# Two-layer graph kernel: fewer padding products, plain fp32 u products for the first pair, a new order

### Which function is being tuned?

```python
Xw = x @ Wv0 + bv0;  sj, si = Xw @ aw[:d], Xw @ aw[d:]
e = leaky_relu(sj[None, :] + si[:, None] + ab, 0.2)
t = adj * exp(e);  t = t / (t.sum(-1) + 1e-12)
H = x @ Wk0[0] + bk0[0] + t @ x @ Wk0[1] + bk0[1] + t @ t @ x @ Wk0[2] + bk0[2]
x1 = layernorm(x + relu(H))
q, k, v = x1 @ Wq1.T + bq1, x1 @ Wk1.T + bk1, x1 @ Wv1.T + bv1
w = adj * exp(q @ k.T);  w = w / w.sum(-1)
out = layernorm(x1 + w @ v)
```

### What does the change do?

Of the eight padding products that ran between the score weights and z, two are left, and they run ahead of the score weights. Wv0t is loaded first and the columns second. The score weights come before the score bias; bq.bk leaves the score bias, writes to another PSUM bank, becomes a call of its own behind z of graph 1, and its copy moves to `attention_columns`. The x part of u of graphs 0 and 1 is formed from the raw fp32 operands, so it no longer waits for their low parts, and x of graph 0 and 1 has its low part waited for in H instead. The lists of four engines have a new order; those of GpSimd, ScalarE and VectorE are cut here.

```diff
@@ -36,7 +36,7 @@
 VS_COLS = V_COLS + N
 REPEAT = 64
 LAST = GRAPHS - PG
-WARM_UP, WARM_UP_LATER = 6, 8
+WARM_UP, WARM_UP_LATER = 6, 2
 BIAS_ROWS = 35
 
 
@@ -182,7 +182,7 @@
         s_bias = xg_bank[:, 0:2 * REPEAT].rearrange("p (k n) -> p k n", n=2)
         m_setup = vo_banks[:, :, 0:D + 2]
         u_setup = vo_banks[:, 0, D + 2:D + 2 + C]
-        c_setup = xg_bank[:, 2 * REPEAT:2 * REPEAT + 1]
+        c_setup = vo_banks[:, 1, D + 2:D + 3]
 
         ld_w = [sem(f"ld_w{n}") for n in range(3)]
         ld_cols, ld_wv0t, ld_wq, ld_wk, ld_v, ld_bv, ld_bias = (
@@ -250,8 +251,8 @@
                 sp.dma_start(adjt_in[:, p], adjt[p]).then_inc(adjt_loaded[p], 16)
 
 
+            sp.dma_start(wv0t_raw[:], Wv0t).then_inc(ld_wv0t, 16)
             sp.dma_start(cols[:], columns).then_inc(ld_cols, 16)
-            sp.dma_start(wv0t_raw[:], Wv0t).then_inc(ld_wv0t, 16)
             load_w(2)
             for g in range(PG):
                 sp.dma_start(xt_in[:, 0, g], xt[0, :, g]).then_inc(first_xt_loaded[g], 16)
@@ -360,11 +361,11 @@
                                         ALU.pow).then_inc(rstd2_set, 1)
 
 
-            low_x(1); low_w(0); low_first_x(1); rstd1_(0); low_x(3); rstd1_(1); w(1); rstd1_(2); low_wt(0)
-            x1_bv_(0); low_wt(1); x1_bv_(1); low_v_weights(1); x1_bv_(2); x1_bv_(3); x1_bv_(4); x1_bv_(5)
...
+            low_w(0); low_x(1); low_first_x(1); rstd1_(0); low_x(3); rstd1_(1); x1_bv_(0); x1_bv_(1)
+            x1_bv_(2); x1_bv_(3); low_v_weights(1); w(1); rstd1_(2); low_wt(0); low_wt(1); x1_bv_(4)
+            x1_bv_(5); rstd2_(0); rstd2_(1); rstd1_(3); low_wt(2); w(3); w(4); x1_bv_(6); x1_bv_(7)
...
 
         @block.scalar
         def _(act):
@@ -501,17 +502,17 @@
                                      scale=rstd2[:, p, i:i + 1]).then_inc(y_out_set[g], 1)
 
 
-            high_w(2); high_w(1); high_x(1); high_first_x(0); high_first_x(1); leaky_(0); e(0); high_z(0)
-            high_z(1); high_w(0); high_z(2); high_z(3); t_rows_(0); high_t(0); leaky_(1); e(1); high_u(0)
-            t_rows_(1); high_u(1); h_bias(0); high_t(1); high_x(2); h_bias(1); high_m(); high_u(2)
...
+            high_first_x(0); high_z(0); high_w(2); high_w(1); high_x(1); high_z(1); leaky_(0); e(0)
+            high_z(2); high_z(3); high_w(0); t_rows_(0); high_t(0); leaky_(1); e(1); high_first_x(1)
+            high_u(0); high_u(1); high_m(); h_bias(0); high_x(2); t_rows_(1); h_bias(1); high_t(1)
+            high_u(2); high_u(3); h_bias(2); h_bias(3); high_z(4); high_z(5); high_x(3); high_v_weights(0)
...
             high_g(1); x1_(5); high_u(6); high_u(7); h_bias(6); h_bias(7); high_x1t(2); high_g(2)
             y_out_(4)
 
         @block.vector
@@ -536,7 +537,6 @@
                 dve.wait_ge(s_bias_mm, 1)
                 ab, bv_aw = cols[:, 0, 5:6], s_bias[:, 0]
                 nc.vector.tensor_scalar(s_const[:, 0:1], bv_aw[:, 0:1], ab, None, ALU.add)
-                nc.vector.tensor_copy(c_const[:], c_setup)
                 nc.vector.tensor_copy(s_const[:, 1:2], bv_aw[:, 1:2]).then_inc(s_const_set, 1)
 
             def low_first_x(g):
@@ -568,7 +568,9 @@
 
                 dve.wait_ge(ld_v, 16)
                 dve.wait_ge(m_hi_set, 1)
+                dve.wait_ge(c_mm, 1)
                 nc.vector.tensor_copy(u_col[:], u_setup[:, 0:C])
+                nc.vector.tensor_copy(c_const[:], c_setup)
                 nc.vector.tensor_copy(v_raw[:, :, D:D + 1], m_setup[:, :, D + 1:D + 2]).then_inc(m_cols_set, 1)
 
             def low_v_weights(r):
@@ -775,26 +777,26 @@
                                         ALU.subtract, ALU.mult).then_inc(y_out_set[g], 1)
 
 
-            score_columns(); low_w(2); score_constants(); s_columns(0); s_columns(1); low_w(1)
-            low_first_x(0); s_columns(2); s_columns(3); alpha_(0); row_sum_eps_(0); row_inv_(0); low_z(0)
-            low_z(1); low_z(2); low_z(3); low_t(0); split_biases(); alpha_(1); row_sum_eps_(1); row_inv_(1)
-            low_u(0); low_u(1); low_t(1); low_x(2); y1_(0); stats1_(0); attention_columns(); y1_(1)
-            stats1_(1); low_u(2); mean1(0); mean1(1); var1(0); low_u(3); low_m(); s_columns(4); s_columns(5)
...
+            score_columns(); score_constants(); s_columns(0); low_first_x(0); low_z(0); s_columns(1)
+            s_columns(2); low_w(2); low_w(1); s_columns(3); alpha_(0); row_sum_eps_(0); row_inv_(0)
+            low_z(1); low_z(2); low_z(3); low_t(0); split_biases(); low_u(0); low_u(1); alpha_(1)
+            row_sum_eps_(1); row_inv_(1); low_x(2); attention_columns(); y1_(0); low_t(1); stats1_(0)
+            mean1(0); y1_(1); stats1_(1); low_u(2); mean1(1); var1(0); low_u(3); s_columns(4); s_columns(5)
...
 
         @block.tensor
         def _(pe):
@@ -844,11 +846,16 @@
 
                 pe.wait_ge(ld_cols, 16)
                 for o in range(C):
-                    mm(s_bias, cols[:, o, 2:3].to_broadcast([128, 128]), aw[o], start=(o == 0), stop=(o == C - 1))
+                    last = mm(s_bias, cols[:, o, 2:3].to_broadcast([128, 128]), aw[o], start=(o == 0), stop=(o == C - 1))
+                last.then_inc(s_bias_mm, 1)
+
+            def c_product():
+
+                pe.wait_ge(ld_cols, 16)
                 for o in range(C):
                     last = mm(c_setup, cols[:, o, 3:4].to_broadcast([128, 128]), cols[:, o, 4:5],
                               start=(o == 0), stop=(o == C - 1))
-                last.then_inc(s_bias_mm, 1)
+                last.then_inc(c_mm, 1)
 
             def m_products():
 
@@ -907,11 +914,14 @@
 
             def u_x(g):
 
-                if g == 0:
-                    pe.wait_ge(w_lo_set[1], 1)
+                pe.wait_ge(z_lo_set, g + 1)
                 if g < PG:
-                    pe.wait_ge(first_xt_lo_set[g], 1)
-                pe.wait_ge(z_lo_set, g + 1)
+                    pe.wait_ge(ld_w[1], 16)
+                    pe.wait_ge(first_xt_loaded[g], 16)
+                    for c in range(C):
+                        mm(u_of(g), xt_in[:, 0, g, c], wk0_raw[:, 1, c], start=(c == 0), stop=False, skip_group_check=True)
+                    return
+                pe.wait_ge(w_lo_set[1], 1)
                 if g >= PG:
                     pe.wait_ge(xt_lo_set[g // PG], 1)
                 split_product(u_of(g), xt_of(g), weights(D, 2 * D), True, False)
@@ -934,6 +944,8 @@
 
                 if g == 0:
                     pe.wait_ge(w_lo_set[0], 1)
+                if g < PG:
+                    pe.wait_ge(first_xt_lo_set[g], 1)
                 pe.wait_ge(h_bias_set, g + 1)
                 split_product(h_of(g), xt_of(g), weights(0, D), False, False)
 
@@ -1012,14 +1024,14 @@
                               [(v_hi[:, p, i], v_lo[:, p, i])], True, True).then_inc(o_mm, 1)
 
 
-            score_bias(); score_weights(); warm_up_later(); z_(0); z_(1); z_(2); spread_s(0); z_(3)
-            m_products(); t_transposes(0); spread_s(1); u_x(0); u_x(1); u(0); u(1); u_x(2); bias_product()
-            t_transposes(1); u_x(3); h_x(0); h(0); h_x(1); h(1); u(2); u(3); z_(4); z_(5); h_x(2); h_x(3)
-            h(2); x1_transposes(0); spread_s(2); h(3); z_(6); z_(7); g_(0); t_transposes(2); u_x(4); u_x(5)
-            u(4); u(5); spread_s(3); x1_transposes(1); vs(0); vs(1); h_x(4); h(4); h_x(5); h(5)
-            t_transposes(3); g_(1); u_x(6); u(6); u_x(7); u(7); o(0); o(1); x1_transposes(2); h_x(6); h_x(7)
-            h(6); h(7); g_(2); vs(2); vs(3); vs(4); x1_transposes(3); o(2); vs(5); last_g(0); last_g(1)
-            o(3); o(4); o(5); vs(6); vs(7); den_mm(6); o(6); den_mm(7); o(7)
+            warm_up_later(); score_weights(); score_bias(); z_(0); z_(1); c_product(); u_x(0); spread_s(0)
+            z_(2); z_(3); m_products(); t_transposes(0); spread_s(1); u_x(1); u(0); u(1); u_x(2)
+            bias_product(); u_x(3); h_x(0); h(0); t_transposes(1); h_x(1); h(1); u(2); u(3); z_(4); z_(5)
+            h_x(2); h(2); spread_s(2); x1_transposes(0); h_x(3); h(3); z_(6); g_(0); u_x(4); t_transposes(2)
+            z_(7); u_x(5); u(4); u(5); spread_s(3); x1_transposes(1); vs(0); vs(1); h_x(4); h(4); h_x(5)
+            h(5); t_transposes(3); g_(1); u_x(6); u(6); u_x(7); u(7); o(0); o(1); x1_transposes(2); h_x(6)
+            h_x(7); h(6); h(7); g_(2); vs(2); vs(3); vs(4); x1_transposes(3); o(2); vs(5); last_g(0)
+            last_g(1); o(3); o(4); o(5); vs(6); vs(7); den_mm(6); o(6); den_mm(7); o(7)
 
 
 def kernel(**inputs):
```

More of the change, by code:

```diff
@@ L225, in two_layer_graph_kernel @@
             sem(n) for n in ("x1t_mm", "x1t_hi_set", "x1t_lo_set", "g_mm", "g_hi_set", "g_lo_set"))
+        c_mm = sem("c_mm")
         e_c_set, last_g_mm, last_g_hi_set = (sem(n) for n in ("e_c_set", "last_g_mm", "last_g_hi_set"))
@@ L360, in rstd2_ @@
                                         ALU.pow).then_inc(rstd2_set, 1)
-            low_x(1); low_w(0); low_first_x(1); rstd1_(0); low_x(3); rstd1_(1); w(1); rstd1_(2); low_wt(0)
-            x1_bv_(0); low_wt(1); x1_bv_(1); low_v_weights(1); x1_bv_(2); x1_bv_(3); x1_bv_(4); x1_bv_(5)
```

(42 more changed lines are left out.)

### What does the profiler show before the change?

How to read it: one execution, slowest core, us unless ns; L and a number is a source line. 1 busy time by engine, 2 the same in 40 slices (tenths; PEclk the granted TensorE clock), 3 DMA queues, 4 the chain that set the end, 5 groups by cost and what they waited for, 6 DMA issues and landing times.

```text
span 65.6 us, 1277 instructions; the slowest of 8 cores (64.0 to 65.6 us)
## 1 busy us (share of the span) xinstructions
PE 58.3 (89%) x385; PEld 52.1 (79%) x385; DVE 47.3 (72%) x193; ACT 37.2 (57%) x108; POOL 25.2 (38%) x46
## 2 busy tenths in 40 slices
PE   4998999999999999999999999999999999984000
PEld 1498638889999999999999999999998898951000
DVE  2100006779595799999897879999999799988950
ACT  0000297299759547994689957780067883474500
POOL 6000000707400004800600204999796992377340
PEclk9999999999999999999999999999999999999995
DMA  0789999999996000000000000000000000005353
GB/s 0 25 213 284 214 270 324 279 317 318 352 329 212 16 0 5 5 0 0 0 0 10 0 0 0 0 0 0 0 0 0 10 0 5 0 0 179 137 197 126
DMA packets 5328, 6.28 MB, mean 96 GB/s; under 512 B 679, under 2 KB 3914, under 8 KB 5322
## 3 DMA queue, kind: packets, MB, share of 16 engines
q1 hardware_dynamic: 5322, 6.20, 32.5%
HBM read 5.15 MB, written 1.05 MB: 95 GB/s over the span
## 4 chain that ended last, share of the span: by engine, by line
PE 80%; DMA 6%; DVE 4%; POOL 2%; issue 1%; ACT 1%; POOLq 1%; SPq 1%; DVEq 0%
PE layer L807 37%; PE vo_banks L807 9%; PE xg_bank L807 8%; DMA wv0t_raw<-in_Wv0t 6%; PE layer L880 5%; PE layer L822 4%; PE sp_bank L839 3%; PE vo_banks L860 3%; PE xg_bank L957 2%; PE sp_bank L905 1%; DVE y L743 1%; DVE stats L750 1%; PE vo_banks L865 1%; PE sp_bank L807 1%; PE sp_bank L898 1%
## 5 line engine op out<-in xcount | busy, mean ns | idle before, releaser
L807 PE MATMUL layer<-w_hi,xt_hi 128*128 128x256 f32 (+1 forms) x40 | 11.7, 293 | 0.0
L807 PE MATMUL layer<-w_hi,xt_lo 128*128 128x256 f32 (+1 forms) x40 | 11.3, 283 | 0.0
L807 PE MATMUL layer<-w_lo,xt_hi 128*128 128x256 f32 (+1 forms) x40 | 11.3, 282 | 0.0
L340 POOL TENSOR_TENSOR rstd<-var_eps,minus_half 128x2 f32<-128x2 f32 x4 | 3.2, 812 | 14.4 <-DVE var_eps L663 14.4
L807 PEld LDWEIGHTS layer<-w_hi,xt_hi 128*128 128x128 f32 x40 | 7.6, 189 | 0.2
L807 PEld LDWEIGHTS layer<-w_lo,xt_hi 128*128 128x128 f32 x40 | 7.6, 189 | 0.0
L807 PEld LDWEIGHTS layer<-w_hi,xt_lo 128*128 128x128 f32 x40 | 7.6, 189 | 0.0
L319 POOL TENSOR_TENSOR xt_lo<-xt_in,xt_hi 128x512 fp32r<-128x512 f32 x2 | 2.7, 1348 | 10.4 <-ACT xt_hi L394 10.4
L822 PE MATMUL layer<-ones_bf 128*128 128x512 bf16 x14 | 5.6, 569 | 0.9 <-DVE ones_bf L519 0.9
L335 POOL TENSOR_TENSOR x_in<-x,bv_all 128x256 f32<-128x256 f32 x8 | 5.8, 737 | 0.0
L382 ACT ACT_TABLE_LOAD x1 | 1.3, 1283 | 7.8 <-DVE w_raw L532 7.8
(11 more groups left out here) (173 smaller groups left out, 189.4 us busy)
## 6 DMA issues: line engine op xcount, KB each, us to landing
x_in<-in_x SPq DMA_DIRECT2D x4, 256.0 KB, 7.6
out<-y SPq DMA_DIRECT2D x8, 128.0 KB, 1.8
wk_raw<-in_Wk SPq DMA_DIRECT2D x3, 256.0 KB, 6.8
xt_in<-in_xt SPq DMA_DIRECT2D x3, 256.0 KB, 7.4
adj_in<-in_adj SPq DMA_DIRECT2D x4, 128.0 KB, 7.0
adjt_in<-in_adjt SPq DMA_DIRECT2D x4, 128.0 KB, 7.3
wv0t_raw<-in_Wv0t SPq DMA_DIRECT2D x1, 256.0 KB, 4.1
w_raw<-in_Wk SPq DMA_DIRECT2D x1, 256.0 KB, 4.5
```

The source lines that it names most:

```text
L340: nc.gpsimd.tensor_tensor(rstd1[:, p], var_eps1[:, p], minus_half[:], ALU.pow).then_inc(rstd1_set, 1)
L807: last = mm(to, s, m, start=start and n == 0, stop=stop and n == len(terms) - 1, skip_group_check=True)
```

### How long did it take before?

| what | us |
|---|---|
| time, median of 3 runs (lowest to highest) | 68.2 (67.82 to 68.21) |
| the profiled execution: time / span of its slowest core | 67.81 / 65.6 |
| TensorE products, busy in the span | 58.3 |
| VectorE / ScalarE / GpSimd, busy | 47.3 / 37.2 / 25.2 |
| granted TensorE clock from 0 to 60 us, share of full speed | 1.00 |

### What did the forecast say?

The prediction took TensorE to set the end in the first fifth: -2.67 - 0.4 + 1.7 + 0.3, about -1.1 us, less 0.2 us lost again, leaves 0.9 us of gain. Forecast 67.3 us, range 66.4 to 68.2.

### Faster or slower?

The edit saved 0.76% of the run time.

The changed kernel takes 67.52 us (median of 19 runs) where the kernel before takes 68.16 us (19 runs): a ratio of 0.9924, with a 95% interval of 0.9898 to 0.9949. That is 0.5 to 0.6 us faster. Disturbed runs, such as those in which the cores of one die show a lower granted clock and take longer, count neither in the ratios nor in the figures over the cores of several executions, so a ratio can differ from the quotient of two medians.

What follows compares the result with a forecast made beforehand.

Steps and rivals of the forecast that it cites:

- Eight padding products, 2.67 us, lie on the path of TensorE, one for one: Between score weights and z: the padding delays the end one for one, so taking it off the path gains 2.67 us.
- Wv0t one slot earlier is worth at most 0.4 us: Load at the start: Wv0t issued at 0.74 instead of 1.18 us, a gain of at most 0.4 us.
- The operands of z land in time; else z starts where it did: z of graph 0 starts near 8.0 us, not 10; if xt or W2 lands just before 10 us, 69.3 us.
- Score bias and bq.bk come onto the path for 1.7 us: Behind the score weights: both leave the shadow of the Wv0t load and add 1.7 us to the path.
- the plain fp32 x part for 0.3 us: x part of u, graphs 0 and 1: 0.87 us each against 0.72 us split, adding 0.3 us for two graphs.
- 0.2 us is lost ahead of the first transposed rows: Before the first transposed rows: VectorE does two low parts of weights ahead of the first alpha, losing about 0.2 us.
- Behind the front only the last part could change, and hardly does: Last part of the kernel: bound by graph 7's scores and VectorE, which the new order hardly shortens; no size given.

### Why was the prediction right, and where its steps were not?

The main cause of the outcome is this. The time is that of the slowest of eight cores. On nearly every core the start of layer 1's setup products is set by the landing of the xt of graphs 2 and 3, before and after, so work taken away ahead of it was free there. Before, the slowest core was one whose TensorE came late to its full rate and had the eight padding products still to run, at first 0.43 us apart where another core had them 0.22 us apart: its setup products started at 13.70 us, on the median core at 12.36. After, they start at 12.06 to 12.60 us on all eight. From the slowest core before to the slowest core after, the start gains 1.10 us and the stretch up to the bias product 0.56 us; the middle of the kernel loses 0.84 us and the end 0.27 us. That makes 0.55 us; the spans differ by 0.6 and the median times by 0.64. The loss behind the bias product comes from the new order above all: with the order before put back behind z of graph 5, the kernel took 0.9819 of the time before, where the whole change takes 0.9924.

More than one execution bears this out. The slowest core lags the median core by 1.2 us in 18 executions of the kernel before and by 0.35 us in 17 of the changed one, while the median core has 64.8 us in both. The lag is 0.4 to 0.55 us in three other kernels with the new front (5 to 9 executions each), 1.0 us with the front before and the new order (4), and 0.65 us with the padding alone cut (2). The late padding is not the only source of the lag, though: before, a core 0.3 us shorter than the slowest waited for weights that landed at 14.14 us.

The prediction said 67.3 us and 0.9 us of gain; 67.52 us lies inside its range, and the direction is right. Its steps:

- *Eight padding products, 2.67 us, lie on the path of TensorE, one for one.* This step failed. It was read from the slowest core, and even there the xt of graphs 2 and 3 landed at 10.60 us, so that only 0.92 us could be won. On the median core the padding lay in the shadow of that load, which z of graph 2 needs. With the padding cut from eight to two and nothing else changed, the setup products started at 12.59 us on the median core in place of 12.36, with TensorE waiting up to 1.5 us for that load; a core at the lower rate was 0.11 us behind the median, where the one before was 1.34 us behind. That kernel took 67.49 us (two runs) where the kernel before took 67.99 beside it.
- *Wv0t one slot earlier is worth at most 0.4 us.* Sized too low: the score weights, now ahead of the score bias and bq.bk, started at 4.3 us on the median core, before at 5.1, and no core waited for Wv0t any more.
- *The operands of z land in time; else z starts where it did.* They did: the xt of graphs 0 and 1 were in by 7.9 us on every core, and z of graph 0 started at 6.1 to 7.3 us, earlier than the 8.0 us forecast. But TensorE came to it earlier still and waited 0.38 to 1.81 us for its xt on six cores, so what was taken away there was free. The bound was one pair further on, and the prediction never asked when the xt of graph 2 lands: 10.64 us on the slowest core after the change.
- *Score bias and bq.bk come onto the path for 1.7 us, the plain fp32 x part for 0.3 us.* The first was sized too high: at full rate they took 0.61 and 0.50 us, and on six cores the score bias stood ahead of the wait for the xt of graph 0, in its shadow. The second was right: 0.86 us for a graph, forecast 0.87.
- *0.2 us is lost ahead of the first transposed rows.* It was not: from the setup products to those transposes it took 2.55 us, before 2.64. A gain was missed instead. With nothing but raw operands to wait for, the x part of u of graph 0 now runs ahead of z of graph 2, while that xt is still on its way. That takes a split x part, 0.72 us, out of the stretch up to the bias product, and the dearer x part of graph 1 gives 0.15 us back: the 0.57 us.
- *Behind the front only the last part could change, and hardly does.* This missed the middle of the kernel. From the bias product to the scores of graph 7 it takes 38.77 us, before 37.97, and the rest 0.17 us more. ScalarE's list ahead of H of graph 4 is one place: there TensorE waits 0.24 us for the bias copy, and a 0.52 us step put back where it was gave 0.2 us of the 0.8. The order as a whole, put on the kernel before, cost 0.5%; behind the new front it costs about 1%.

The steps at fault had opposite signs, so the sum came out nearer than they did; that the number came so close is luck in part. What stays open is the rest of the 0.80 us in the middle. The order from z of graph 5 on makes 0.47 us of it, of which one step is shown; the other 0.33 us lies ahead of z of graph 5 or comes with the front. Open is also why one core comes to its full rate later than another. The length of its wait for Wv0t does not tell: the core that waited 0.60 us ran bq.bk ahead of the wait in 0.50 us, already at full rate, and the one that waited 0.27 us ran it in 0.85.

### What carries over to other kernels?

A page of the slowest core tells what bounds that core. Before work is priced as lying on the path, look at the same step on the other cores, and at how far behind a load's landing it starts. Where it follows the landing by the same time on most cores (here 2.18 us on six of eight), removing work ahead of it only helps the core that lags. A load that lands late on one core remains: in the profile of the run that kept the new front and put the order before back, the latest setup products, at 13.18 us, followed an xt that landed at 11.23 us. And a list of steps is tuned to the moments at which its inputs come: one step of TensorE brought forward needed a step of VectorE brought forward with it, or 1.1 us of the gain went into a wait.

### What did the runs show of the hardware that had not been expected?

The same eight score-weight records took 1.13 us on one core and 2.05 us on another in the same execution, and eight padding products 1.91 and 2.88 us, while the granted clock read 1.00 on both: near the start, the durations of equal products and the intervals between them tell the level of TensorE's clock and that column does not. Loads that were issued in the same order at the same time land at different moments by core: in the kernel before, the wait for the xt of graph 2 ended at 10.31 us on core 0 and at 11.05 us on core 2. The Trainium skill, DMA: Bandwidth & Descriptors, section "Two DMAs through the same engine are not ordered", says that descriptors start in order within one queue of one DMA engine. No run here shows where a single descriptor starts. In the changed kernel the xt of graphs 2 and 3, the eighth transfer issued and 256 KB, landed 6.29 us after its issue, and the first xt, of 128 KB each, 3.8 us after theirs.
